# Two half-size projection products of each middle tile replaced by seven quarter-size products each

## What was changed

In tiles 1 to 6 the last two half-size products of the projection (o = 5 and 6, factors p = 3 and 4) are no longer formed as such. Each is a product of a half-size block of h with a half-size block of weights; it is now formed by the same scheme one level down, as seven quarter-size products (XQ) of 16 matmuls over 256 output columns, for each of the two (w = 0, 1). The blocks of h for both are the unsplit ones, so that products 3 and 4 are added to a second place in xr as well (k = 1). VectorE forms four sums of quarter blocks of h for each w (dve_s, 128x2048 each) and adds each quarter product to xr (dve_quarter, 128x256). The sums of the next tile's input move from behind product 4 to behind product 3. The weight sums for the second level are formed once, in tile 0 (dve_t), and stored to DRAM with the unchanged quarters (sp_halves, sp_sums). The upper four rows of every tile from 1 on are normalised by GpSimd instead of VectorE (by_pool). Tiles 0 and 7 keep the seven half-size products. Not shown: the counting of semaphores (up_no, bank_done, row_done and others), which follows the new order.

```diff
+XQ = [(1, 0, 0, 0), (2, 0, 0, 1), (6, 0, 1, 0), (5, 1, 1, 1), (7, 1, 1, 0), (3, 0, 1, 1), (4, 1, 0, 0)]
+XP = [5, 6]
...
+    wx_d = nc.dram_tensor("wx", [2, 4, 128, 2, 8 * 256], BF16, kind="Internal").ap()
...
+    def two_level(t):
+
+        return 1 <= t < NT2 - 1
+
+    def n_p(t):
+
+        return NPJ - 2 if two_level(t) else NPJ
+
+    def updates(t):
+
+        for o in range(n_p(t)):
+            for k in range(2 if two_level(t) and o in (3, 4) else 1):
+                for r in range(4):
+                    yield o, r, k
+        if two_level(t):
+            for w in range(2):
+                for j in range(len(XQ)):
+                    for r2 in range(2):
+                        yield "x", w, j, r2
...
+    def sum_place(w, i):
+
+        if w == 1 and i < 3:
+            return l2s[:, 2048 * i:2048 * i + 2048].rearrange("p (r i) -> p r i", i=256)
+        return part(0, w, i // 2, i % 2)
+
+    def operand(w, name, kc, r2):
+
+        if name[0] == "A":
+            return h_sb, part_at(1, w, int(name[2]) - 1, int(name[1]) - 1) + T2 * kc + 128 * r2
+        i = int(name[1]) - 1
+        if w == 1 and i < 3:
+            return l2s, 2048 * i + 256 * kc + 128 * r2
+        return h_sb, part_at(0, w, i // 2, i % 2) + T2 * kc + 128 * r2
...
         uses += [("q", t, g) for g in quads(t)]
-        uses += [("p", t, 2 * o + hf) for o in range(NPJ) for hf in range(2)]
+        uses += [("p", t, 2 * o + hf) for o in range(n_p(t)) for hf in range(2)]
+        uses += [("x", t, i) for i in range(8) if two_level(t)]
...
+            elif kind == "x":
+                e.wait_ge(p_x, px_no(t, i // 4, min(2 * (i % 4) + 1, 6), 1))
             else:
-                e.wait_ge(p_pr, o_no(t, i // 2, 3))
+                if t == 0 and i // 2 in XP:
+                    e.wait_ge(v_t2, 4 * (i // 2 - 4))
+                if i % 2 == 0:
+                    e.wait_ge(p_ph, ph_no(t, i // 2))
+                else:
+                    e.wait_ge(p_pr, o_no(t, i // 2, 3))
...
+            if t == 1 and i == 0:
+                e.wait_ge(d_wx, 16 * 14)
+            n = 1 if i % 4 == 3 else 2
+            e.dma_start(out=dst[:, 0:2048 * n].rearrange("p (b x) -> p b x", b=n),
+                        in_=wx_d[i // 4, i % 4, :, 0:n]).then_inc(d_rs[u % NRS], 16)
...
+            if t == 0:
+                for w in range(2):
+                    sp_halves(e, w)
+            for o in range(n_p(t)):
+                if t == 0 and o in XP:
+                    sp_sums(e, o - 5)
                 for hf in range(2):
                     load_piece(e, use_no[("p", t, 2 * o + hf)] + NRS)
+            if two_level(t):
+                for i in range(8):
+                    load_piece(e, use_no[("x", t, i)] + NRS)
...
+    def sp_halves(e, w):
+
+        m = PJ[XP[w]][1]
+        for hf, half, at in [(0, 0, (0, 0)), (1, 0, (0, 1)), (1, 1, (2, 1))]:
+            e.dma_start(out=wx_d[w, at[0], :, at[1]].rearrange("p (k x) -> p k x", x=256),
+                        in_=wpq_d[m, hf].rearrange("p (k x) -> p k x", x=512)
+                        [:, :, 256 * half:256 * half + 256]).then_inc(d_wx, 16)
+
+    def sp_sums(e, w):
+
+        e.wait_ge(v_t2, 4 * w + 4)
+        for i, at in enumerate([(1, 1), (1, 0), (2, 0), (3, 0)]):
+            e.dma_start(out=wx_d[w, at[0], :, at[1]].rearrange("p (k x) -> p k x", x=256),
+                        in_=part(0, w, i // 2, i % 2)).then_inc(d_wx, 16)
...
-        return NCH - ROWS <= gr < NCH - 4
+        return gr // ROWS > 0 and gr % ROWS < 4
...
                 pe_product(e, t, o)
+            if two_level(t):
+                for w in range(2):
+                    pe_quarters(e, t, w)
...
+    def pe_quarters(e, t, w):
+
+        kind = "VU"[w]
+        banks = [pB[i] for i in proj_banks(t, kind)]
+        if w == 0:
+            for hf in range(2):
+                e.wait_ge(v_cb, c_no(t, 3, hf))
+        ops = {1: "A11", 2: "A12", 6: "S2", 5: "S1", 7: "S3", 3: "S4", 4: "A22"}
+        for j, (p, _, _, v) in enumerate(XQ):
+            if j % 2 == 0:
+                piece = wait_piece(e, ("x", t, 4 * w + j // 2))
+            if p in (6, 5, 7, 3):
+                e.wait_ge(v_l2, l2_no(t, w, int(ops[p][1]) - 1))
+            for r2 in range(2):
+                if j < 2:
+                    e.wait_ge(v_up, up_table[(t, 3 + w, v + 2 * r2, 1)])
+                else:
+                    e.wait_ge(v_up, up_table[(t, "x", w, j - 2, r2)])
+                for kc in range(8):
+                    buf, at = operand(w, ops[p], kc, r2)
+                    mm = e.matmul(banks[v + 2 * r2][:, 0:256], buf[:, at:at + 128],
+                                  piece[:, 2048 * (j % 2) + 256 * kc:2048 * (j % 2) + 256 * kc + 256],
+                                  start=(p in (1, 2, 5) and kc == 0), stop=(kc == 7),
+                                  skip_group_check=True)
+                mm.then_inc(p_x, 1)
...
+        if k:
+            tok, col = (0, 1) if p == 5 else (1, 0)
...
+    def dve_quarter(e, t, w, j, r2):
+
+        p, th, ch, v = XQ[j]
+        gr = ROWS * t + 4 * w + 2 * th + r2
+        bank = pB[proj_banks(t, "VU"[w])[v + 2 * r2]]
+        e.wait_ge(p_x, px_no(t, w, j, r2))
+        first = {0: None, 1: 0, 2: None, 3: None, 4: 3, 5: 2, 6: None}[j]
+        if first is None:
+            e.wait_ge(v_up, up_table[(t, 3 + w, 2 * th + r2, 1)])
+        else:
+            e.wait_ge(v_up, up_table[(t, "x", w, first, r2)])
+        at = 512 * (1 - w) + 256 * ch
+        xh = xr[gr % ROWS][:, at:at + 256]
+        acc = R2(6, gr) if ch else R2(1 - w, gr)
+        e.scalar_tensor_tensor(xh, bank[:, 0:256], svm[:, 1:2], xh, OP.mult, OP.add,
+                               accum_out=acc if j in (1, 4, 5, 6) else None).then_inc(v_up, 1)
+
+    def dve_s(e, t, w, i):
+
+        A = lambda a, b: part(1, w, b - 1, a - 1)
+        out = sum_place(w, i)
+        x, y, op = [(A(2, 1), A(2, 2), OP.add), (sum_place(w, 0), A(1, 1), OP.subtract),
+                    (A(1, 1), A(2, 1), OP.subtract), (A(1, 2), sum_place(w, 1), OP.subtract)][i]
+        if w == 0:
+            for hf in range(2):
+                e.wait_ge(v_cb, c_no(t, 3, hf))
+            e.wait_ge(p_pr, o_no(t, 3, 3))
+        elif i < 3:
+            e.wait_ge(a_h, h_no(w_of(t, NQ - 1), "21"))
+        else:
+            e.wait_ge(p_pr, o_no(t, 4, 3))
+        if i in (1, 3):
+            e.wait_ge(v_l2, l2_no(t, w, i // 3))
+        e.tensor_tensor(out, x, y, op).then_inc(v_l2, 1)
+
+    def dve_t(e, w, i):
+
+        o = XP[w]
+        ps = [wait_piece(e, ("p", 0, 2 * o + hf))[:].rearrange("p (k x) -> p k x", x=512)
+              for hf in range(2)]
+        B = lambda a, b: ps[a - 1][:, :, 256 * (b - 1):256 * (b - 1) + 256]
+        T = lambda i: part(0, w, i // 2, i % 2)
+        e.wait_ge(p_pr, o_no(0, 3 + w, 3))
+        x, y = [(B(1, 2), B(1, 1)), (B(2, 2), T(0)), (B(2, 2), B(1, 2)), (B(2, 1), T(1))][i]
+        if i in (1, 3):
+            e.wait_ge(v_t2, 4 * w + (1 if i == 1 else 2))
+        e.tensor_tensor(T(i), x, y, OP.subtract).then_inc(v_t2, 1)
...
+        if not two_level(gr // ROWS):
+            e.tensor_scalar(R2(2, gr), R2(0, gr), R2(1, gr), -1.0 / D, OP.add, OP.mult
+                            ).then_inc(v_mn, 1)
+            return
+        e.tensor_scalar(R2(7, gr), R2(0, gr), R2(1, gr), R2(6, gr), OP.add, OP.add).then_inc(v_m0, 1)
+        e.wait_ge(v_m0, gr - ROWS + 1)
+        e.tensor_scalar(R2(2, gr), R2(7, gr), -1.0 / D, 0.0, OP.mult, OP.add).then_inc(v_mn, 1)
...
                     dve_combo(e, t, o + 2, hf)
-            if o == 4 and t + 1 < NT2:
+            if two_level(t):
+                if o in (3, 4):
+                    for r in range(4):
+                        dve_update(e, t, o, r, 1)
+                if o == 1:
+                    for i in range(3):
+                        dve_s(e, t, 1, i)
+                if o == 3:
+                    for i in range(4):
+                        dve_s(e, t, 0, i)
+                if o == 4:
+                    dve_s(e, t, 1, 3)
+            if t == 0 and o in (3, 4):
+                for i in range(4):
+                    dve_t(e, o - 3, i)
+            if o == (3 if two_level(t) else 4) and t + 1 < NT2:
                 for i in range(4):
                     dve_sum(e, t + 1, i + 1)
+            if o == n_p(t) - 1 and two_level(t):
+                dve_quarters(e, t)
+                return
...
+    def dve_quarters(e, t):
+
+        rows = [ROWS * t + r for r in range(4)]
+        for w in range(2):
+            for j in range(len(XQ)):
+                for r2 in range(2):
+                    dve_quarter(e, t, w, j, r2)
+                if w == 1 and j < 2:
+                    for gr in rows[2 * j:2 * j + 2]:
+                        dve_mean2(e, gr)
+                if w == 1 and j in (2, 3):
+                    for gr in rows[2 * j - 4:2 * j - 2]:
+                        dve_var2(e, gr)
+                if w == 1 and j == 5:
```

(107 more changed lines are left out.)

## The program it belongs to

```python
# x: (8, 8192, 1024), one of the 8 sequences per core
x = layernorm(x + attention(x, Wq, Wk, Wv, Wo, norm_w))   # causal linear attention, 8 heads of 128,
                                                          # denominator, rmsnorm per head, Wo
h = gelu(x @ q8(W_fc).T + b_fc + 2.0 * (x @ A_fc.T) @ B_fc.T)          # 1024 -> 4096
y = layernorm(x + h @ q8(W_proj).T + b_proj + 2.0 * (h @ A_proj.T) @ B_proj.T)   # 4096 -> 1024
# q8(w): w rounded to 8 bits by one scale for the tensor, kept as float
# layernorm without weights, eps 1e-5
```

## Where the time went without the edit

| what | value |
|---|---|
| time, median of 3 (lowest, highest) | 2638.86 us (2638.67, 2640.26) |
| profiled execution | 2640.26 us, span 2638.7 us on core 3 |
| spans of the 8 cores | 2630.2 to 2638.7 us |
| PE busy | 2594.8 us, 98% |
| VectorE (DVE) busy | 1669.0 us, 63% |
| ScalarE (ACT) / GpSimd (POOL) busy | 982.3 us, 37% / 595.3 us, 23% |
| DMA | 564.88 MB, mean 214 GB/s |
| chain that ended last: share of PE | 92%, 29% of it the projection's matmuls (L973) |

### One profiled run, no edit

One profiled execution on the slowest core, in us unless ns is written; L12 is line 12 of the kernel. 1 busy time (PEld: TensorE's weight loads), 2 busy tenths in 40 slices (PEclk: granted clock), 3 DMA queues, 4 the chain that ended last, 5 costly groups with the idle time before them and its releaser, 6 DMA issues.

```text
span 2638.7 us, 43313 instructions; the slowest of 8 cores (2630.2 to 2638.7 us)
## 1 busy us (share of the span) xinstructions
PE 2594.8 (98%) x13478; PEld 1224.2 (46%) x13478; DVE 1669.0 (63%) x2914; ACT 982.3 (37%) x1706; POOL 595.3 (23%) x593
## 2 busy tenths in 40 slices
PE   7999999999999999999999999999999999999998
PEld 3455554444444445444444444444444444444443
DVE  2688887888778875464664664664664664664663
ACT  2333333333333334750540640541631631522622
POOL 1323333444444443230110210210110210200301
PEclk9999999999999999999999999999999999999999
DMA  9999998999999998685765775764875865864742
GB/s 193 189 243 251 246 248 203 254 253 253 220 244 246 243 225 217 155 248 196 234 194 192 224 204 188 229 212 179 243 209 172 246 217 169 244 210 162 240 175 94
DMA packets 370830, 564.88 MB, mean 214 GB/s; under 512 B 214624, under 2 KB 290528, under 8 KB 354176
## 3 DMA queue, kind: packets, MB, share of 16 engines
q1 hardware_dynamic: 337568, 451.78, 64.3%
q0 software_dynamic: 32896, 110.08, 14.0%
q10 hardware_dynamic: 144, 0.26, 0.0%
HBM read 418.89 MB, written 115.34 MB: 202 GB/s over the span
## 4 chain that ended last, share of the span: by engine, by line
PE 92%; DVE 3%; DMA 2%; issue 1%; SPq 1%; ACT 1%; DVEq 0%; POOL 0%; ACTq 0%; POOLq 0%
PE pB L973 29%; PE pB L946 27%; PE pR L721 15%; PE pR L806 8%; PE pR L726 6%; PE pR L892 2%; PE pS L782 1%; PE pA L791 1%; PE pA L794 1%; DMA wst<-wfcT 1%; PE pA L765 1%; DVE ksum L1013 1%; PE pS L837 1%; DMA wq_hi<-wqT 1%; SPq L535 0%
## 5 line engine op out<-in xcount | busy, mean ns | idle before, releaser
L973 PE MATMUL pB<-ring,h_sb 128*128 128x512 bf16 x3520 | 761.0, 379 | 0.0
L946 PE MATMUL pB<-x,ring 128*128 128x512 bf16 x3360 | 726.7, 379 | 0.8 <-ACT s1b L1437 0.8
L973 PEld LDWEIGHTS pB<-ring,h_sb 128*128 128x128 bf16 x3520 | 344.3, 98 | 415.4
L946 PEld LDWEIGHTS pB<-x,ring 128*128 128x128 bf16 x3360 | 328.7, 98 | 397.5 <-issue 2.8
L1255 DVE SCALAR_TENSOR_TENSOR xr<-pB,svm,xr 128x512 f32<-128x512 f32 x224 | 168.1, 751 | 343.7 <-PE pB L973 343.7
L1509 ACT ACTIVATE junk<-xr 128x1024 bf16<-128x1024 f32 x60 | 63.4, 1057 | 678.8 <-DVE xr L1255 678.8
L704 POOL DMA_DIRECT2D y<-xr x63 | 34.7, 552 | 965.4 <-DVE xr L1278 954.6
L806 PE MATMUL pR<-WoT,o2f 128*128 128x512 bf16 x1024 | 243.4, 381 | 1.3 <-ACT k_sb L1462 0.8
L721 PE MATMUL pR<-x_fm,WkT 128*128 128x512 bf16 x1024 | 236.5, 381 | 4.8 <-DMA WkT<-wkT 4.8
L726 PE MATMUL pR<-WvT,x_fm 128*128 128x512 bf16 x1024 | 234.3, 380 | 0.1
L721 PE MATMUL pR<-x_fm,WqT 128*128 128x512 bf16 x960 | 220.7, 379 | 0.0
(11 more groups left out here) (121 smaller groups left out, 2823.7 us busy)
## 6 DMA issues: line engine op xcount, KB each, us to landing
ring<-wpq SPq DMA_DIRECT2D x112, 1024.0 KB, 6.8
ring<-wf SPq DMA_DIRECT2D x120, 896.0 KB, 9.4
xr<-x SPq DMA_DIRECT2D x64, 512.0 KB, 7.7
wst<-wfcT SPq DMA_DIRECT2D x64, 512.0 KB, 6.3
x1s<-xr POOLq DMA_DIRECT2D x64, 512.0 KB, 6.9
wst<-wprojT SPq DMA_DIRECT2D x64, 512.0 KB, 6.7
xr<-x1s SPq DMA_DIRECT2D x64, 512.0 KB, 12.0
y<-xr POOLq DMA_DIRECT2D x63, 512.0 KB, 6.3
```

Of the source, the lines that this page charges most:

```text
L946: mm = e.matmul(bank[:], piece[:, 896 * kc + 128 * m:896 * kc + 128 * m + 128], x2[:, 2048 * xb + 512 * kc:2048 * xb + 512 * kc + 512], st ...
L973: mm = e.matmul(banks[r][:], h_sb[:, at:at + 128], piece[:, 512 * k:512 * k + 512], start=(p in (1, 2, 5) and hf == 0 and k == 0), stop=(h ...
```

## A guess before measuring

TensorE was taken to bound the projection unless VectorE becomes the limit. Per middle tile, a 4.1 us pause less 3.4 us of matmul time saved loses 0.7 us, about 4 us in six tiles: 2643 us, range 2631 to 2655.

## Measured

Run time went up by 0.82%.

| what | before | after |
|---|---|---|
| time, median | 2639.01 us | 2660.68 us |
| ratio after / before, 95% interval | | 1.0082 [1.0066, 1.0098] |
| profiled execution, span | 2640.26 us, 2638.7 us on core 3 | 2665.47 us, 2663.9 us on core 2 |
| TensorE (PE) busy | 2594.8 us | 2577.1 us |
| VectorE (DVE) busy | 1669.0 us | 1797.6 us |

The kernel became 0.82% slower.

A forecast was written before the change was run, and what follows sets the result against it.

The forecast's parts named there:

- 224 matmuls of 256 columns take 24.1 us in place of 27.5: Projection, middle tiles: quarter products replace 2 x 64 matmuls, so TensorE's work falls 3.4 us per tile, 20.6 in six.
- 4.1 us after TensorE needs it: Before the third quarter product: TensorE stands still about 4.1 us per tile, waiting for VectorE's first quarter update.
- the first update's 0.75: VectorE from the end of product 3: product 3's last update, first item in its fixed order, takes 0.75 us.
- four sums over quarter blocks: VectorE after product 3's updates: four sums of h take 5.2 us, as do four of the next tile.
- 21.3: VectorE's total in us from the end of product 3 through the first quarter update, in its fixed order.
- 0.7 was forecast: Net per middle tile: 4.1 - 3.4 = 0.7 us lost, about 4 us in six tiles.
- the way to the slower end: After each pause the granted clock falls for a while; two us more per tile would give 2655 us.
- the weight sums in tile 0 fit into idle time: Tile 0: forming the second-level weight sums fits into idle time; no cost was put in the sum.
- VectorE was to keep up later: Later quarter products: VectorE has only 0.9 us of updates per 1.7 us of matmuls and keeps up.
- the loads to come in time: Weight loads for quarter products: 0.5 MB per 1.7 us, started seven pieces ahead.
- the norms on GpSimd to be off the path: The norms moved to GpSimd are off the path; no time was put on them.

## Review

### Why the prediction was wrong

The forecast was 2643 us, no change; the kernel took 2660.68 us, 0.82% more. **The main cause of the loss is the pause that VectorE's order makes in each of tiles 1 to 6, before TensorE's third quarter product, together with the low TensorE clock around its end: 3.1 us standing still, and 1.5 to 2.9 us lost at half clock, six times.** It is shown by removal: with VectorE's order changed (both updates of a row block together, the next tile's sums between the quarter updates) and all quarter products kept, the kernel took 2628.9 us; with only the sums moved, which shortens the pause from 3.1 to 1.75 us, 2639.5 us. A second cause, about 6 us, is a wait in tile 1 for the stores of the weight sums.

- The forecast let TensorE set the time, and 224 matmuls of 256 columns take 24.1 us in place of 27.5. This was right in kind. Without a pause they take 24.45 us against 27.6, so 3.2 us are saved per tile and not 3.4. Half of a 512-column matmul's 0.215 us is 0.1075; measured are 0.109 (5.24 us for 48). By the Trainium skill's page "TensorE: Matmul & The Clock Gate", section "Back-to-back issue gap", an isolated matmul has a small fixed cost beside its columns, 262 cycles at 256 columns, 109 ns; the trace agrees, with 0.109 us in a dense stream.
- VectorE, in its fixed order, was to reach the first quarter update 4.1 us after TensorE needs it. Place and cause were right, the size a little too long. TensorE's wait is 3.10 us, and from start to start the first two quarter products cost 3.3 us more than without it (6.76 against 3.49). The sum had counted single durations where instructions without a gap follow each other faster: the first update's 0.75 is 0.67, and four sums over quarter blocks take 4.73 us and not 5.2. (Its terms for VectorE add up to 21.2 us, not 21.3.) Pause and saving were both put too high, so the errors partly cancel: 3.3 less 3.2 is 0.1 us lost per tile, where 0.7 was forecast.
- **The step that failed: the net per tile was summed as if the granted clock stayed at 1.00.** Its fall was named only as the way to the slower end, at 2 us per tile: the right size, as it turned out, but left out of the sum. The trace has it at most pauses: the clock records show a stretch at 0.50 that begins around the end of 42 of the 48 pauses on 8 cores, and on the slowest core of all six. There the 112 quarter-product matmuls behind the pause took 13.73 to 15.10 us against 12.22 at full clock, 12.3 us in all. That the clock is the cause of this and not the memory traffic or the small matmuls is shown by the kernel with the pause shortened to 1.75 us, where the same matmuls with the same loads take 12.22 us in every tile, with no stretch at 0.50. The same page of the Trainium skill, section "HAM oscillation — how this bites in real kernels", describes a kernel that waits for a DMA in each pass of its loop, so that the clock falls again and again and each pass starts with slow matmuls; the trace shows the same pattern, with another wait and 1.5 to 2.9 us lost per tile on the slowest core.
- **The second step that failed: that the weight sums in tile 0 fit into idle time, and so cost nothing.** VectorE's part does: TensorE waits for it nowhere in tile 0. But the stores of the second set of sums to DRAM are issued only after product 5 has ended (by the trace from 1263.95 us on), and ScalarE's first gelu of tile 1 overwrites what they read; it waited 6.10 us for them, and TensorE for it. TensorE stood for 4.12 us there and then ran at half clock for a while: tile 1's first-projection products and the wait took 102.7 us (1276.89 to 1379.56) instead of 96.7. With all seven half-size products kept and only this preparation added, the kernel took 2648.2 us against 2639.9; with the stores issued one product earlier in the kernel without the pause, the wait was gone and the time went from 2628.9 to 2621.9 us.
- Added to the forecast of 2643 us, the 12.3 us of the clock alone reach the upper end of the range (an estimate, 2655 us), and the 6.0 us at the start of tile 1 lead out of it.
- VectorE was to keep up later, the loads to come in time, and the norms on GpSimd to be off the path. All three held in tiles 1 to 6: TensorE waits for no load there, even where the quarter products run without a pause. In tile 0, where the weight sums are stored, 9 of the 32 cores in the traces of the four altered kernels waited 0.2 to 2.4 us for a weight load, and none of the 16 in those of before and after.

The sum with what was measured, for the slowest core from its first feed-forward matmul to the end (1533.0 us after, 1512.5 before; over all eight cores 1527.1 to 1533.0 after, 1512.5 each before):

| part | us |
|---|---|
| matmul time saved, 6 x 3.18 | -19.1 |
| pauses, 6 x 3.27 | +19.6 |
| half clock at their ends and behind them | +12.3 |
| start of tile 1, with its stretch of half clock | +6.0 |
| short gaps at the starts of tiles (six of 0.2, and waits of 0.4 in two) | +2.3 |
| sum; measured | +21.1; +20.5 |

The slowest core also began this part 4.7 us later than before (1130.9 against 1126.2 us), in code that the change doesn't touch. The cores after lie between 1112.5 and 1130.9 there and before between 1117.7 and 1126.2, so this is more spread and no clear shift; where it comes from was not tried.

### What to carry to other kernels

When work is taken off a busy TensorE and given to another engine, sum that engine's fixed order from the last free point to the first result that TensorE needs, and count the clock behind the pause as well: here 3.1 us of pause cost up to 6 us. Part of what stood ahead of the urgent updates here was work with time to spare, the sums for the next tile; with these moved in between the quarter updates and the updates of a row block put together, the same change gave 0.6% instead of taking 0.8%. A store that is issued late in one phase can hold up the engine that reuses its source in the next: here by 6 us, once.

### What the runs showed that was not expected

- The clock fell around the end of the pause, not with its start: the low stretches begin between 1.0 us before and 1.2 us after the matmuls resume, 29 of the 42 before. In tile 1 of the slowest core the clock was 1.00 while TensorE stood still (1453 to 1455 us) and 0.50 from about 1457 us on. So the fall costs matmul time almost in full.
- Its cost is not in proportion to the pause. Pauses of 3.1 us brought a stretch of half clock in 42 of 48 cases, the shortened ones of 1.75 us in none of 48; for 1.35 us less pause the kernel became about 21 us faster in all.
